# A decoder layer on one core: variance and power on GpSimd, centred weights, keys rounded by ScalarE, sums in pairs, and a new place for the maxima stores

## The edit

The variance comes on GpSimd from the raw two-part statistics of VectorE, in six small steps and one power, in place of VectorE's aggregation and guess and GpSimd's 14 Newton steps. The scale of a row is then one product over the whole item on GpSimd, in place of 12 activations of ScalarE. The mean is not subtracted: the key and value weights are centred once, with a matrix of ones. GpSimd adds the two parts of a key once, in place, and ScalarE rounds the sum; GpSimd subtracts. TensorE sums two chunks in a row at every even chunk. SyncE issues the stores of the negated maxima behind chunk 10's wait and node load instead of ahead of them.

```diff
-CONTEXT_ARRAYS = ("stats", "mv", "half", "bits", "newton", "rstd", "shift")
-CONTEXT_SIGNALS = ("stats_made", "var_made", "guess_made", "rstd_made", "xn_made")
-
-
-def guess(dve, at, n, step):
-
-    half, bits = at["half"][:], at["bits"][:]
-    if step == 0:
-        dve.tensor_scalar(half, at["mv"][:, :, 1], EPS_LN, 0.5, ALU.add, ALU.mult).then_inc(at["guess_made"], 1)
-        return
-    dve.wait_ge(at["guess_made"], 3 * n + step)
-    if step == 1:
-        dve.tensor_scalar(bits, half.bitcast(I32), 1, None, ALU.logical_shift_right).then_inc(at["guess_made"], 1)
-    else:
-        dve.tensor_scalar(at["rstd"][:].bitcast(I32), bits, -1.0, float(0x5ef759df), ALU.mult, ALU.add)\
-           .then_inc(at["guess_made"], 1)
+CONTEXT_ARRAYS = ("stats", "spread", "square", "rstd")
+CONTEXT_SIGNALS = ("stats_made", "rstd_made", "xn_made")
 
 
 def inverse_deviation(pool, at, n):
 
-    y, a, shift, half = at["rstd"][:], at["newton"][:], at["shift"][:], at["half"][:]
-    zero, one_half = at["whole"][:, 0, :], at["whole"][:, 1, :]
-    pool.wait_ge(at["guess_made"], 3 * (n + 1))
-    for step in range(RSTD_STEPS):
+    stats, d, v, rstd = at["stats"], at["spread"][:], at["square"][:], at["rstd"][:]
+    wide, tiny, power = (at["whole"][:, m, :] for m in range(3))
+    pool.wait_ge(at["stats_made"], NC * (n + 1))
+    steps = ((d, stats[:, :, 1], stats[:, :, 4], ALU.subtract), (d, d, d, ALU.mult), (d, d, wide, ALU.mult),
+             (v, stats[:, :, 2], stats[:, :, 5], ALU.add), (d, d, tiny, ALU.add), (v, v, d, ALU.add))
+    for step, (out, in0, in1, op) in enumerate(steps):
         if step:
-            pool.wait_ge(at["rstd_made"], RSTD_STEPS * n + step)
-        out, in0, in1, op = {
-            0: (a, y, y, ALU.mult), 1: (a, a, half, ALU.mult), 2: (a, one_half, a, ALU.subtract),
-            3: (y, y, a, ALU.mult)}[step % 4] if step < 4 * NEWTON else {
-            0: (a, at["mv"][:, :, 0], y, ALU.mult), 1: (shift, zero, a, ALU.subtract)}[step - 4 * NEWTON]
+            pool.wait_ge(at["rstd_made"], (RSTD_STEPS + 1) * n + step)
         pool.tensor_tensor(out, in0, in1, op).then_inc(at["rstd_made"], 1)
+    pool.wait_ge(at["rstd_made"], (RSTD_STEPS + 1) * n + RSTD_STEPS)
+    pool.tensor_tensor(rstd, v, power, ALU.pow).then_inc(at["rstd_made"], 1)
+
+
+def normalise(pool, at, n, half):
+
+    pool.wait_ge(at["rstd_made"], (RSTD_STEPS + 1) * (n + 1))
+    x = at["xin"][:, half, :, :]
+    pool.tensor_tensor(x, x, strided(at["rstd"][:], [[1, NC], [0, D]]), ALU.mult).then_inc(at["xn_made"], 1)
 
...
+            pe.wait_ge(w_scaled, 2)
+            for n, name in enumerate(("xk", "xv")):
+                mm = pe.matmul(psum[:, 2, n * D:(n + 1) * D], C("ones"), prep[name][:], start=True, stop=True)
+            mm.then_inc(sum_made, 1)
...
-            act.wait_ge(start["rstd_made"], RSTD_STEPS)
-            for c in range(NC):
-                at = start["xin"][:, 0, c, :]
-                act.activation(at, at, ACT.Identity, bias=start["shift"][:, c:c + 1],
-                               scale=start["rstd"][:, c:c + 1]).then_inc(start["xn_made"], 1)
...
-            for name in ("xq", "xqp", "xk", "xkp", "xv"):
+            for name in ("xk", "xv"):
+                dve.tensor_scalar(prep[name][:], W(name), W("gamma"), float(D) ** 0.5, ALU.mult, ALU.mult)\
+                   .then_inc(w_scaled, 1)
+            for name in ("xq", "xqp"):
                 own.mark(dve.tensor_scalar(prep[name][:], W(name), W("gamma"), None, ALU.mult))
...
+            dve.wait_ge(sum_made, 1)
+            for n, name in enumerate(("xk", "xv")):
+                own.mark(dve.scalar_tensor_tensor(out=prep[name][:], in0=psum[:, 2, n * D:(n + 1) * D], scalar=-1.0 / D,
+                                                  in1=prep[name][:], op0=ALU.mult, op1=ALU.add))
...
-            dve.wait_ge(start["stats_made"], NC)
-            for c in range(NC):
-                dve.bn_aggr(start["mv"][:, c, :], start["stats"][:, c, :]).then_inc(start["var_made"], 1)
-            dve.wait_ge(start["var_made"], NC)
-            for step in range(3):
-                guess(dve, start, 0, step)
...
             inverse_deviation(pool, start, 0)
+            normalise(pool, start, 0, 0)
...
-        STATS_AT = (4, 6, 8, 10, 12, 14, 16)
-        GUESS_AT = (17, 18, 19)
+        STATS_AT = (4, 6, 8, 10, 12, 14)
...
-                    if c == NC - 2 and live(i, p + 1):
-                        negated_maxima(i, p + 1)
-
                     if live(i, p) and (c + QC < NC or live(i, p + 2)):
                         sp.wait_ge(s_made, NC * seq(i, p) + c + 1)
                         bias(p, (c + QC) % NC)
+                    if c == NC - 2 and live(i, p + 1):
+                        negated_maxima(i, p + 1)
...
-                    pe.wait_ge(xn_made, NC * (seq(i, n) + 1))
+                    pe.wait_ge(xn_made, seq(i, n) + 1)
...
                     if c == 0 and live(i, p - 1):
-                        values(i, p - 1, NC - 1)
-                    if c > 0 and live(i, p):
-                        values(i, p, c - 1)
+                        for last in (NC - 2, NC - 1):
+                            values(i, p - 1, last)
+                    if c > 0 and c % 2 == 0 and live(i, p):
+                        for done in (c - 2, c - 1):
+                            values(i, p, done)
...
+            def rounded(i, n, r):
+
+                act.wait_ge(k_sum, NB * seq(i, n) + r + 1)
+                if r == 0:
+                    positive(act, stack_got[n % 2], 16 * 3 * NG * pair(i, n))
+                    positive(act, g_made, NB * NMX * (seq(i, n) - 1))
+                act.copy(khi[:, n % 2, r * KB:(r + 1) * KB], kt[:, r, 0, :]).then_inc(k_hi, 1)
+
...
-                    n, step = (p + 3, c - 9) if c >= 9 else (p + 2, c + 3)
-                    if step < NC // 2 and later(i, n):
-                        act.wait_ge(rstd_made, RSTD_STEPS * (seq(i, n) + 1))
-                        for t in (2 * step, 2 * step + 1):
-                            at = xin[:, n % 2, t, :]
-                            act.activation(at, at, ACT.Identity, bias=shift[:, t:t + 1], scale=rstd[:, t:t + 1])\
-                               .then_inc(xn_made, 1)
+                    if c == 10 and live(i, p + 2):
+                        rounded(i, p + 2, 0)
+                    if c in (0, 2) and live(i, p + 1):
+                        rounded(i, p + 1, 1 + c // 2)
...
-                    elif step is not None:
-                        dve.wait_ge(stats_made, NC * seq(i, n) + 2 * step)
...
-                    if step:
-                        for c in (2 * step - 2, 2 * step - 1):
-                            dve.bn_aggr(mv[:, c, :], stats[:, c, :]).then_inc(var_made, 1)
-                    if later(i, n) and j in GUESS_AT:
-                        step = GUESS_AT.index(j)
-                        if step == 0:
-
-                            dve.wait_ge(var_made, NC * (seq(i, n) + 1))
-                            positive(dve, xn_made, NC * seq(i, n))
-                        guess(dve, start, seq(i, n), step)
...
                     inverse_deviation(pool, start, seq(i, p + 3))
+                    normalise(pool, start, seq(i, p + 3), (p + 3) % 2)
                 n = p + 2
                 if live(i, n):
-                    for r in range(NB):
-                        cols = slice(r * KB, (r + 1) * KB)
-                        t = kt[:, r, :, :]
-                        pool.wait_ge(k_turned, NB * seq(i, n) + r + 1)
-                        if r == 0:
-
-                            positive(pool, stack_got[n % 2], 16 * 3 * NG * pair(i, n))
-                            positive(pool, g_made, NB * NMX * (seq(i, n) - 1))
-                        positive(pool, k_split, NB * seq(i, n) + r)
-                        pool.tensor_tensor(khi[:, n % 2, cols], t[:, 0, :], t[:, 1, :], ALU.add).then_inc(k_hi, 1)
-                        pool.tensor_tensor(k32[:], t[:, 0, :], t[:, 1, :], ALU.add).then_inc(k_sum, 1)
-                        pool.wait_ge(k_hi, NB * seq(i, n) + r + 1)
-                        pool.wait_ge(k_sum, NB * seq(i, n) + r + 1)
-                        pool.tensor_tensor(klo[:, n % 2, cols], k32[:], khi[:, n % 2, cols].bitcast(F32),
-                                           ALU.subtract).then_inc(k_split, 1)
+                    for r in range(NB + 1):
+                        if r < NB:
+                            t = kt[:, r, :, :]
+                            pool.wait_ge(k_turned, NB * seq(i, n) + r + 1)
+                            pool.tensor_tensor(t[:, 0, :], t[:, 0, :], t[:, 1, :], ALU.add).then_inc(k_sum, 1)
+                        if r:
+                            cols = slice((r - 1) * KB, r * KB)
+                            pool.wait_ge(k_hi, NB * seq(i, n) + r)
+                            pool.tensor_tensor(klo[:, n % 2, cols], kt[:, r - 1, 0, :], khi[:, n % 2, cols].bitcast(F32),
```

(51 more changed lines are left out.)

## The program it belongs to

```python
def _layernorm(x, gamma, beta):
    mu = jnp.mean(x, axis=-1, keepdims=True)
    var = jnp.mean(jnp.square(x - mu), axis=-1, keepdims=True)
    return (x - mu) * jax.lax.rsqrt(var + LN_EPS) * gamma + beta
...
kv_in = _layernorm(encoder_output, gamma, beta)      # 32 x 1500 x 128
k = kv_in @ Wqkv[D_MODEL:2 * D_MODEL].T
v = kv_in @ Wqkv[2 * D_MODEL:].T
...
k = _rope(k, cos[:L_kv], sin[:L_kv])
scores = jnp.einsum('bhqd,bhkd->bhqk', q, k) * SCALE   # 16 heads of 8, 56 queries
scores = scores + _temporal_bias(L_q, L_kv)[None, None, :, :]
attn = jax.nn.softmax(scores, axis=-1)
attended = jnp.einsum('bhqk,bhkd->bhqd', attn, v)
```

## The kernel as it stood

| | before |
|---|---|
| median of three runs | 1285.74 us |
| the profiled execution, time / span | 1282.31 / 1280.4 us |
| TensorE matmul busy | 1005.7 us (79%) |
| slices of the page (of 40) in which TensorE is busy 90% or more | 26 |
| VectorE busy | 973.9 us (76%) |
| ScalarE busy | 696.6 us (54%) |
| GpSimd busy | 790.3 us (62%) |
| L801 matmuls (maxima), idle before them for VectorE (L894) | 6.9 us |
| L749 matmuls (scores), idle before them for node loads | 28.6 us |
| L859 ScalarE normalising, 372 times | 161.6 us |
| query loads of 28 KB (b_qs), median from issue to landing | 1.7 us |

### One profiled run, no edit

One profiled execution on the slowest core, in us unless ns is written; L12 is line 12 of the kernel. 1 busy time (PEld: TensorE's weight loads), 2 busy tenths in 40 slices (PEclk: granted clock), 3 DMA queues, 4 the chain that ended last, 5 costly groups with the idle time before them and its releaser, 6 DMA issues. The chain is left out here.

```text
span 1280.4 us, 33097 instructions
## 1 busy us (share of the span) xinstructions
PE 1005.7 (79%) x10840; PEld 712.9 (56%) x10840; DVE 973.9 (76%) x2479; ACT 696.6 (54%) x1138; POOL 790.3 (62%) x942
## 2 busy tenths in 40 slices
PE   3467327999999999999999999999999997830570
PEld 3215214666666666666666666666666665830450
DVE  4887848899898989988998889989898981470014
ACT  2334123666667766676766667766667755220332
POOL 2253038687788887788787778887788870107241
PEclk8789667999999999999999989999999999855695
DMA  6100044666666667665667766666766553901103
GB/s 195 48 1 1 35 112 107 146 164 170 172 166 147 154 160 168 174 169 146 154 164 172 174 150 152 154 156 167 178 169 149 131 142 97 336 0 33 40 28 95
DMA packets 97354, 168.94 MB, mean 132 GB/s; under 512 B 49994, under 2 KB 69242, under 8 KB 96792
## 3 DMA queue, kind: packets, MB, share of 16 engines
q1 hardware_dynamic: 95640, 165.98, 51.7%
q0 software_dynamic: 1664, 2.31, 0.6%
HBM read 80.89 MB, written 13.95 MB: 74 GB/s over the span
## 5 line engine op out<-in xcount | busy, mean ns | idle before, releaser
L894 DVE TENSOR_REDUCE b_mx<-psum 128x1 f32<-128x500 f32 x672 | 434.4, 668 | 52.4 <-PE psum L801 51.3
L848 ACT ACTIVATE b_prob<-psum 125x896 f32<-125x896 f32 x384 | 352.3, 917 | 90.6 <-PE psum L749 81.2
L801 PE MATMUL psum<-b_khi,b_qmax 128*128 128x500 f32 x672 | 312.3, 471 | 11.0 <-DVE b_mx L894 6.9
L749 PE MATMUL psum<-b_qstack,b_stack 123*125 123x224 f32 x1536 | 247.2, 284 | 47.7 <-DMA b_qstack<-bias_nodes 28.6
L749 PEld LDWEIGHTS psum<-b_qstack,b_stack 123*125 123x125 f32 x1536 | 217.7, 191 | 79.6 <-DMA b_qstack<-bias_nodes 35.9
L734 PE MATMUL psum<-b_prob,cross_vx 125*32 125x112 f32 x6144 | 229.1, 267 | 0.7 <-ACT b_prob L848 0.5
L734 PEld LDWEIGHTS psum<-b_prob,cross_vx 125*32 125x32 f32 x6144 | 135.6, 110 | 131.6 <-issue 125.5
L801 PEld LDWEIGHTS psum<-b_khi,b_qmax 128*128 128x128 f32 x672 | 129.4, 193 | 74.9 <-issue 40.8
L859 ACT ACTIVATE xin<-xin,ctx_shift,ctx_rstd 125x128 f32<-125x128 f32 x372 | 161.6, 486 | 6.0 <-POOL ctx_shift L186 6.0
L962 POOL TENSOR_TENSOR b_qstack<-b_qs,ct 96x896 fp32r<-96x896 f32 x96 | 158.5, 1677 | 0.0
L985 POOL TENSOR_TENSOR b_klo<-b_k,b_khi 128x500 fp32r<-128x500 f32 x96 | 129.3, 1347 | 14.1 <-POOL b_k L982 0.5
(11 more groups left out here) (207 smaller groups left out, 1148.5 us busy)
## 6 DMA issues: line engine op xcount, KB each, us to landing
b_stack<-b_khi SPq DMA_DIRECT2D x256, 187.5 KB, 3.3
b_qstack<-bias_nodes SPq DMA_DIRECT2D x384, 91.0 KB
b_stack<-b_klo SPq DMA_DIRECT2D x128, 187.5 KB, 3.6
xin<-ctx_in SPq DMA_DIRECT2D x32, 672.0 KB
c_w<-w SPq DMA_DIRECT2D x2, 2048.0 KB, 11.8
o_sums<-b_o SPq DMA_DIRECT2D x32, 112.0 KB, 2.4
c_o<-o_sums SPq DMA_DIRECT2D x4, 896.0 KB, 7.6
b_qs<-xq_split SPq DMA_DIRECT2D x96, 28.0 KB, 1.7
```

The source lines that it names most:

```text
L749: mm = pe.matmul(psum[0:CH, 2 * (c % 2) + g // 2, GC * (g % 2):GC * (g % 2 + 1)], stack[0:97 + 2 * HAT, n % 2, g, c * CH:(c + 1) * CH], qs ...
L801: pe.matmul(psum[:, BK[j % 2], 0:KB], qmax[:, n % 2, :, :].rearrange("p h q -> p (h q)")[:, m * 128:(m + 1) * 128], khi[:, n % 2, r * KB:( ...
L848: act.activation(prob[:, c % 3, :].rearrange("p (a c) -> p a c", a=2), psum[0:CH, 2 * (c % 2):2 * (c % 2) + 2, 0:HALF], ACT.Exp).then_inc( ...
L894: dve.tensor_reduce(mx[:, j % NMX, j // NMX:j // NMX + 1], psum[:, BK[j % 2], 0:KB], AX.X, ALU.max).then_inc(g_red, 1)
```

## Measured

Slower: a run takes 4.2% more time than it did.

The change made the kernel slower: 1334.67 us, median of four runs (1328.97 to 1345.17), beside 1284.57 us for the kernel before. The ratio is 1.0417, 95% interval 1.0365 to 1.0469, some 50 us (the plain quotient of the two medians is 1.039). The execution that was profiled took 1345.17 us, the longest of the four, so sums over its trace come out some 10 us above the median.

What follows compares the result with a forecast made beforehand. TensorE was taken to set the pace in the loop over 32 items. Stores 37 plus moved sum 15 minus paired sums 19 gave +33 us, taken a little lower: 1316 us predicted, between 1256 and 1345.

Steps and rivals of the forecast that it cites:

- The stores' delay: End of each item: negated maxima stores issued later, next first scores 1.2 us later for 31 items, 37 us lost.
- The sums of two chunks in a row: TensorE's order: half the switches into sums saved, six at about 0.6 us an item, 19 us gained in all.
- one sum that moves into the busy stretch: TensorE: one sum leaves the stretch waiting for node loads for the busy one behind; 0.5 us, 15 us lost in all.
- The work taken from the small engines: VectorE and ScalarE work exchanged for one wide GpSimd product; lies in idle time, should buy almost nothing directly.
- The forecast of 30 us: Whole kernel: sum +33 us, taken a little less for unloaded engines; 1316 us predicted, slower 0.58.

## Looking back

### Why the prediction was right in its sign and its cause, and wrong in two terms

**The main cause** is the place of the three maxima stores. SyncE issues them behind a wait for the scores of chunk 10; so they start 0.39 us after those scores instead of 1.47 us ahead of them, and the next item's first scores, which read what they write, come later. Moved alone, in the kernel before, the stores cost 35 us (ratio 1.0271, 1.0228 to 1.0314). With them put back in the changed kernel, 1334.67 us became 1283.96 us (1.0022, 0.9998 to 1.0047). The one run has the move without the rest of the change, the other the rest without the move, so the cause is shown from both sides.

**The stores' delay** was predicted from the queue's rows at 1.2 us an item, 37 us in all: the last store is issued later, by the wait and one node load, and lands an estimated 1.7 us after that. In one item of the trace the next scores started 1.44 us after it. The stretch from the scores of chunk 10 to those of the next chunk 0 went from 3.67 to 4.87 us, which is 1.2 us. The waits for these stores in the profile grew by 38.8 us (9.7 to 48.5). That the move alone cost 35 us, near the 37, is partly luck: two effects that the sum did not have went against each other. The clock fell 18 times in the loop of that kernel, while its waits for node loads fell from 28.6 to 14.8 us. In the changed kernel those waits are the same with the stores put back (23.2 us) and without (22.7 us), and there the same move costs 50 us; how much of the difference comes from that was not tested.

**The clock was the term that was left out.** TensorE stands for 1.7 to 1.8 us at the end of nearly every item, and in 18 places of the loop the granted clock then fell from 2.4 to 1.2 GHz; 32 sums took 1.72 instead of 0.97 us there. The stretch from chunk 0 to chunk 8, which has no part in the stores, grew from 17.96 to 19.06 us; with the stores put back it is 18.28 us. With 1.34 us of products that nothing reads put into the stand the stores came as late, the clock stayed up, that stretch went down to 18.30 us, and the kernel took 1312.25 us: about 20 of the 50 us are the clock's and 30 the stand's, each good to 7 to 9 us. The Trainium skill, "TensorE: Matmul & The Clock Gate", section "HAM oscillation — how this bites in real kernels", describes waits for transfers inside a loop that put the clock down in every turn. This trace agrees in kind, though not in every turn: of 28 stands at items' ends in the loop, 18 had a fall within 1.7 us behind them, and no fall came elsewhere. The trace puts 26 of these stands, with 16 of the falls, down to the stores; 25 of the 26 lasted 1.68 to 1.82 us.

**The sums of two chunks in a row** were booked as a gain of 19 us, for six switches fewer at 0.1 us each, and as a loss of 15 us for one sum that moves into the busy stretch: a net gain of 4 us. Together they cost: 7 us by the ratios with the stores ahead (0.9966 to 1.0022, the intervals barely miss each other; 4 us by the medians), 14 us with the stores behind. The step that failed was to price one order by the spacing of its instructions in another. With the sums in every second chunk, the maxima of the chunks between follow one another with less in between, while VectorE takes 0.67 us to reduce each. With the stores ahead, pairs in place of single sums took 7.3 us off TensorE's busy time (998.1 to 990.8) and 8.7 us off its idle time before the scores (54.0 to 45.3), but the idle time before the maxima rose by 19 us, from 10.8 to 29.8. The weight loads of the maxima, which partly overlap other products, waited 80.2 us for VectorE, 226 times, against 21.2 us, 73 times. What the pairs saved went into the wait at the maxima. The share of the moved sum in it was not measured by itself.

**The work taken from the small engines** was predicted to bring almost nothing directly. Alone, with stores and sums as before, it brought 0.3%, 4 us (0.9966, 0.9939 to 0.9994), although VectorE, ScalarE and GpSimd together were busy some 200 us less than before (973.9 to 914.0, 696.6 to 602.5 and 790.3 to 744.4 us): in this loop TensorE, not they, sets the pace.

The forecast of 30 us was thus right in direction and in mechanism for the stores, and its range, 1256 to 1345 us, held. The measured 50 us are the stand, about 30 us, and the clock, about 20 us, which the sum did not have. The rest about cancels: the moved work gained 4 us, and the sums in pairs, booked with a net gain of 4 us, cost 4 to 7 us.

### What to carry to other kernels

In a queue that issues in program order, a small store that the next stage waits for must not stand behind a wait for late work: compare when its data is ready with when the queue lets it go, and add its own issue time (2.34 us for three stores here). Price a new stand of TensorE twice, once for the stand and once for what the clock loses behind it; cheap products in the stand show the second part by themselves. The spacing of instructions in one order does not price another order, when a second engine nearly as busy takes its turn in between.

### What the runs showed of the hardware that was not expected

Behind 18 of the 28 stands at items' ends in the loop of the kernel after, most of 1.7 to 1.8 us, the clock fell; stands of the same length in the other items had no fall behind them. In five items TensorE had also stood for 1.2 to 3.0 us for a node load some 5 us earlier, and all five had a fall; of the other 23, 13 had one. Nor does the length of a stand decide by itself: in the kernel before, stands of 2.33 and 2.52 us had no fall behind them, and one of 2.27 us had. With 1.34 us of products within the stand the clock stayed up in the whole loop.

On GpSimd one power of 12 elements a partition took 2.28 us, while the sums and products of the same size took about 0.21 us; the product over 1536 elements took 2.75 us. The groups of the kernel after, from 500 to 760 us (busy time and mean ns):

```profile
L178 POOL TENSOR_TENSOR xin<-xin,ctx_rstd 125x1536 f32<-125x1536 f32 x9 | 24.8, 2753 | 0.7
L171 POOL TENSOR_TENSOR ctx_rstd<-ctx_square,whole 125x12 f32<-125x12 f32 x9 | 20.5, 2278 | 0.7
...
L169 POOL TENSOR_TENSOR ctx_spread<-ctx_spread,whole 125x12 f32<-125x12 f32 x18 | 3.8, 209 | 1.4
```
